# Gated cross-attention and LoRA-FFN block: an earlier GpSimd rstd for batch 0, and another PSUM half for the context sums of batch 2

### Which function is being tuned?

```python
t = Wt @ v;  p = Wp @ ctx;  g = Wg @ ctx          # (256 x 1024) per batch
att = sum over the rows and columns of a group of p * g   # 8 groups of 32 rows
y = Wz_grouped @ (att * t)
yn = (y - mean) * rsqrt(var + 1e-5)                # mean and var over a group
x = x + tanh(g_xattn) * (yn * gn_w + gn_b + v)
# FFN: layernorm, 1024x1024 base product, 8 experts of rank 16, top 2 of 8
h = layernorm(x)
x = x + tanh(g_ffn) * (h @ W_base.T + b_base + 2 * lora(h, router))
```

### What was edited?

GpSimd's list has the group rstd of batch 0 in front of the eight low parts of chunk 0 instead of behind five of them. The context sums of batch 2 go to the right half of bank 5, whose left half takes S of that batch for t = 1, instead of bank 3. TensorE therefore waits, before these sums, for the FFN results of batch 0 to be read for t = 0 only. VectorE's centring of S for batch 2 waits, for t = 0 too, until both halves of S have been scaled.

```diff
         def c_row_bank(b):
-            if early(b):
-                return bank[4 if b else 2][:, C:2 * C]
-            return bank[3 if is_batch(b, 2) else 2][:, 0:C]
+            if is_batch(b, 0, 1, 2):
+                return bank[(2, 4, 5)[b]][:, C:2 * C]
+            return bank[2][:, 0:C]
...
+            rstd_group(0)
             half_low(0, 0)
-            half_low(0, 1, 1)
-            rstd_group(0)
-            half_low(0, 1, KH - 1, 1)
+            half_low(0, 1)
             half_low(1, 0, 2)
             rstd_x(1)
...
             def center_s(b, t):
                 dve.wait_ge(c_row_done, count(1, b, 1))
-                dve.wait_ge(s_scaled_ready, count(T, b, t + 1))
+                dve.wait_ge(s_scaled_ready, count(T, b, T if is_batch(b, 2) else t + 1))
...
             first_chunk(1, 0)
-            pe.wait_ge(banks_read, banks_read_by(0, 1))
+            pe.wait_ge(banks_read, banks_read_by(0, 0))
             ctx_rows(2)
             next_gram(2)
```

### What does the profiler show before the change?

The page is one execution under the profiler, slowest core; times in us unless marked ns, Lnnn a source line. Parts: engine busy times, 40 slices in busy tenths (PEclk is TensorE's granted clock), DMA queues, the critical chain, the costliest instruction groups (busy, mean ns, idle before and its releaser), DMA issues.

```text
span 383.7 us, 6246 instructions
## 1 busy us (share of the span) xinstructions
PE 367.0 (96%) x2146; PEld 347.3 (91%) x2146; DVE 244.2 (64%) x722; ACT 169.9 (44%) x283; POOL 178.8 (47%) x114
## 2 busy tenths in 40 slices
PE   8995899985999999999999999999999999999996
PEld 8673689975999989999899999999899999999996
DVE  1374989896568775766767665767667664562501
ACT  1553768521373456452582346552583352043030
POOL 0129399327440686237740685336840583032511
PEclk9999699996999999999999999999999999999999
DMA  8999902211471346031831237031731301001102
GB/s 284 353 388 382 371 12 109 62 49 56 141 244 56 112 166 219 1 123 42 272 110 58 106 119 263 0 109 55 257 125 55 109 14 44 0 2 55 56 0 109
DMA packets 20867, 48.80 MB, mean 127 GB/s; under 512 B 2161, under 2 KB 6385, under 8 KB 20849
## 3 DMA queue, kind: packets, MB, share of 16 engines
q1 hardware_dynamic: 20528, 48.54, 36.0%
q10 hardware_dynamic: 320, 0.03, 0.1%
HBM read 40.18 MB, written 8.39 MB: 127 GB/s over the span
## 4 chain that ended last, share of the span: by engine, by line
PE 69%; POOL 11%; DVE 6%; DMA 4%; SPq 3%; ACT 3%; issue 3%; DVEq 0%; POOLq 0%; ACTq 0%
PE bank L1172 52%; PE bank L1182 8%; POOL w_ext_lo L509 6%; PE bank L1288 5%; PE bank L1258 3%; DMA w_ext_raw<-in_w_ext_t 3%; DVE x L933 1%; DVE x_stats L939 1%; POOL cd_lo L480 1%; ACT y L625 1%; PE bank L1228 1%; ACT w_ext_hi L665 1%; DMA out<-fin 1%; POOL x_rstd L469 1%; DVE x_stats L808 1%
## 5 line engine op out<-in xcount | busy, mean ns | idle before, releaser
L1172 PE MATMUL bank<-w_ext_hi,xt_hi 128*128 128x384 f32 (+1 forms) x384 | 132.1, 344 | 0.2 <-DVE xt_lo L953 0.2
L1172 PE MATMUL bank<-w_ext_lo,xt_hi 128*128 128x384 f32 (+1 forms) x384 | 129.3, 337 | 0.0
L1172 PE MATMUL bank<-w_ext_hi,xt_lo 128*128 128x384 f32 (+1 forms) x384 | 129.2, 336 | 0.0
L1172 PEld LDWEIGHTS bank<-w_ext_hi,xt_hi 128*128 128x128 f32 x384 | 72.4, 189 | 1.3 <-DVE xt_lo L953 0.5
L1172 PEld LDWEIGHTS bank<-w_ext_hi,xt_lo 128*128 128x128 f32 x384 | 72.2, 188 | 0.5 <-issue 0.2
L1172 PEld LDWEIGHTS bank<-w_ext_lo,xt_hi 128*128 128x128 f32 x384 | 72.1, 188 | 0.0
L503 POOL TENSOR_TENSOR fin<-fin,resid 128x1024 f32<-128x1024 f32 x15 | 35.9, 2394 | 33.0 <-ACT fin L651 19.8
L651 ACT ACTIVATE fin<-bank,fin_shift,fin_scale 128x384 f32<-128x384 f32 (+1 forms) x45 | 25.4, 633 | 40.1 <-PE bank L1288 25.7
L480 POOL TENSOR_TENSOR cd_lo<-cd_raw,cd_hi 128x1024 fp32r<-128x1024 f32 x10 | 23.8, 2402 | 25.9 <-ACT cd_hi L595 25.9
L625 ACT ACTIVATE y<-x,x_neg_mean 128x1024 f32<-128x1024 f32 x16 | 18.4, 1152 | 36.2 <-DVE x_var L946 35.5
L497 POOL TENSOR_TENSOR resid<-x,tf_bias 128x1024 f32<-128x1024 f32 x14 | 33.3, 2400 | 0.5
(11 more groups left out here) (140 smaller groups left out, 701.3 us busy)
## 6 DMA issues: line engine op xcount, KB each, us to landing
out<-fin SPq DMA_DIRECT2D x15, 512.0 KB, 3.0
cd_raw<-in_ctx_cols SPq DMA_DIRECT2D x14, 512.0 KB, 6.7
xd_raw<-in_x_cols SPq DMA_DIRECT2D x14, 512.0 KB, 7.5
cs_raw<-in_ctx SPq DMA_DIRECT2D x14, 512.0 KB, 5.0
x_w<-in_x SPq DMA_DIRECT2D x14, 512.0 KB, 3.3
w_ext_raw<-in_w_ext_t SPq DMA_DIRECT2D x4, 768.0 KB, 13.6
w_ext_raw<-in_w_ext_t SPq DMA_DIRECT2D x2, 784.0 KB, 12.8
cd_first<-in_ctx_cols SPq DMA_DIRECT2D x4, 256.0 KB, 4.2
```

The source lines that it names most:

```text
L1172: last = nc.tensor.matmul(dst, w_at(weights[a], k), m_at(moving[c], k), start=(k == 0 and (a, c) == PARTS[0]), stop=(k == steps - 1 and (a ...
```

### How fast was the old version?

| what | before |
|---|---|
| time, median of 3 runs | 385.32 us (384.88 to 385.51) |
| the profiled execution: its time, its span | 385.49 us, 383.7 us |
| TensorE busy | 367.0 us (96%) |
| VectorE busy | 244.2 us (64%) |
| ScalarE busy | 169.9 us (44%) |
| GpSimd busy | 178.8 us (47%) |
| granted TensorE clock, whole span | 0.981 |
| granted clock, 40.00 to 50.00 us | 0.76 |
| granted clock, 90.50 to 96.30 us | 0.53 |
| granted clock, 96.30 to 99.20 us | 1.00 |

### What was predicted before the run?

TensorE, busy 96% of the span, was taken to set the time, with two of its few long idle stretches removable: 385.3 - 5.7 (early rstd) - 7.1 (context sums) = 372.5 us, between 370.4 and 376.0.

### Did it help?

Run time went down by 3.0%.

| what | after |
|---|---|
| time, median of 4 runs | 373.23 us (372.70 to 373.73) |
| the kernel before, timed beside it | 385.10 us |
| ratio after to before | 0.9697 (0.9670 to 0.9725) |
| the profiled execution: its time, its span | 372.70 us, 370.9 us |
| TensorE busy | 361.9 us (98%) |

A forecast was written before the change was run, and what follows sets the result against it.

The forecast's parts named there:

- The first part: GpSimd's group rstd of batch 0 put ahead of the low parts: their stream, and TensorE behind it, 5.7 us earlier (5.4 to 6.1).
- the rstd 5.4 us sooner: VectorE's 5.47 us wait for GpSimd's rstd: rstd at about 28.1 us, the chain behind it about 5.4 us sooner.
- the stretch behind it 5.7: GpSimd's low parts of chunks 1 and 2, following ScalarE's high parts, and TensorE behind them: 5.4 to 6.1 us earlier.
- The second part: TensorE's 5.70 us wait before the context sums goes; the next product, begun at 100.04 us, gains 6.6 to 7.4: 7.1.
- VectorE's low part of the context becomes the bound: Product after the context sums and transposes: also needs VectorE's low part, ready at 92.64 us; TensorE's own work ends by 93.4.
- The longer wait of the centring costs nothing: VectorE's centring of S, batch 2: its longer wait adds no time, as both scalings follow ScalarE's reading.
- Both gains reach the end: Behind the second gain TensorE hardly idles, so 5.7 and 7.1 us both reach the kernel's end.
- The sum: Whole kernel: 385.3 - 5.7 - 7.1 = 372.5 us.
- the first term: The 5.7 us taken off for the early rstd, within 5.4 to 6.1 us.

### Why was the prediction right in time, and where its steps missed?

The main cause of the outcome: two waits of over 5 us were taken off the chain that sets the end, and they were independent. One was VectorE's for GpSimd's group rstd (5.47 us, now 0.59), the other TensorE's for the reading of the second half of the FFN's results ahead of the context sums (5.70 us, now gone). With GpSimd's early rstd alone the kernel took 380.12 us, with the context sums in bank 5 alone 378.18 us, against 384.60 us beside them; the ratios, 0.9873 and 0.9818, multiply to 0.9693, and both parts together gave 0.9697 (373.23 us).

- **The first part: the rstd 5.4 us sooner, the stretch behind it 5.7.** The mechanism held: the chain through VectorE's new residual, ScalarE's list and GpSimd's low parts moved together, and GpSimd's gap between the low parts of the large weight's first and second chunk shrank from 6.45 to 0.64 us. The size did not: the stretch from the group variance to TensorE's product behind the low parts became 4.79 us shorter in the changed kernel and 4.80 with the rstd alone. This is the term of the sum that was mis-sized. The prediction gave the rstd no more time than the 0.69 us of its old place, where VectorE stood still. In its new place it ran from 27.08 to 28.77 us beside VectorE's addition of the inputs (26.93 to 28.21) and took 1.69 us; so VectorE went on 4.88 us sooner and not 5.47. The Trainium skill ("SBUF — State Buffer", section "SBUF: two separate sides") says that VectorE, in an instruction with two SBUF inputs, and a GpSimd instruction that reads SBUF take one shared pair of ports in turn: whoever starts first has it for its whole instruction. The trace agrees: 0.56 us after VectorE's addition ended the `pow` was done. VectorE's second sum of the residual, now beside GpSimd's low parts, also took 2.04 us instead of 1.28, but that cost next to nothing (4.88 us there, 4.79 at the end of the stretch), as in the kernel before ScalarE's next step had stood 0.7 us longer behind TensorE's transposes. The size also depends on the execution: two other executions with the rstd in its old place took 39.14 and 38.23 us for this stretch, not the 39.64 of the profile before; against the 34.84 us with the early rstd that is a gain of 3.4 to 4.8 us.
- **The first part works through the lists, not through TensorE's clock.** The prediction counted the lists alone. With the rstd left in its old place and useless products put into TensorE's first idle stretch (5.45 us from 34.4 us on before), the clock stood at 1.00, and the kernel took 384.52 us, a ratio of 0.9979 (0.9949 to 1.0010). GpSimd's low parts of the second chunk came 0.7 us sooner, against 4.8 us with the early rstd. So it was the lists; the clock alone moved GpSimd by those 0.7 us, and no gain in time can be told from none.
- **The second part gains 7.1 us, more than the wait of 5.70.** It measured 7.28 us in the traces, made up of three things: the wait of 5.70 gone, 2.52 saved on the context sums and the products of S at full clock (8.71 to 6.19 us), and 1.10 lost to a new wait (0.80 us from the transposes to the next product became 1.90); the remaining 0.16 lies ahead of the sums. The clock's share was shown by itself: with the wait kept and only useless products put into it, the kernel took 383.19 us instead of 384.60. That share ran from 1.3 to 2.4 us in three profiled executions with the idle stretch. The Trainium skill ("TensorE: Matmul & The Clock Gate", Part 1) says that the number of half-speed products at a kernel's start varies from run to run; here the stretch at the lower clock, in the middle of the kernel, varied from 2.8 to 5.8 us. That this is why the context sums in bank 5 alone brought 6.4 us by the medians, and not 7.3, is not shown.
- **VectorE's low part of the context becomes the bound.** Right: it ended at 86.89 us and TensorE went on at 86.99, although the profile names "issue" for that wait. The reading of the second half, which this product still waits for, had ended at 84.74.
- **The longer wait of the centring costs nothing.** The traces bear it out, with a reason beside the one given: the centring began at 87.10 us behind VectorE's own shifts (86.80 to 87.02 us), while ScalarE had finished the second scaling at 86.53. No run tried this wait alone.
- **Both gains reach the end.** Right: 0.26 us of 12.07 was given back by the next batch, and nothing measurable after it.
- **The sum.** The forecast saving of 12.8 us came out as 11.9, with the first term 0.9 us too large and the second 0.2 too small in the traces; the kernel before was 0.2 us faster beside it than the forecast's 385.3. So 373.23 us stands against the forecast 372.5.

### What carries over to other kernels?

On an engine with a fixed list, ask what stands behind a short instruction that others wait for: 0.7 us of `pow` behind 5.9 us of other work held up VectorE, ScalarE, TensorE and GpSimd's own later work, and moving it cost 1.0 us, because a VectorE addition runs beside its new place. A wait of TensorE can have two prices, the wait (here 5.7 us) and the slower clock behind it (here 1.3 to 2.4 us); read both from the trace, and expect the second to vary. Before you count an instruction at its old duration in a new place, look at what VectorE does at that time.

### What did the runs show of the hardware that was not expected?

A VectorE instruction lasted here through many instructions of GpSimd, not just through one. In the kernel before with 22 useless products put into TensorE's first idle stretch (from 34.06 us), the profiled execution took 386.53 us itself, the longest of ten, and in it VectorE's addition of the inputs (1.28 us with GpSimd at rest) took 7.31 us. Its timelines, first GpSimd, then VectorE, then TensorE:

```profile
50.67 11.72 POOL L509 TENSOR_TENSOR w_ext_lo<-w_ext_raw,w_ext_hi 128x384 fp32r<-128x384 f32 x12
62.34 2.40 POOL L533 TENSOR_TENSOR b_up_lo<-b_up_raw,b_up_hi 128x1024 fp32r<-128x1024 f32 x1
67.50 0.70 POOL L485 TENSOR_TENSOR g_rstd<-g_var_eps,minus_half 128x2 f32<-128x2 f32 x1 [2.76 <-DVE g_var_eps L910]
```

```profile
58.51 7.31 DVE L829 SCALAR_TENSOR_TENSOR x_w<-cs_raw,tg,x_w 128x1024 f32<-128x1024 f32 x1
65.75 1.21 DVE L839 TENSOR_TENSOR resid<-x,tf_bias 128x1024 f32<-128x1024 f32 x1
66.88 0.28 DVE L993 TENSOR_TENSOR hct_lo<-bank,hct_hi 128x128 fp32r<-128x128 f32 x1
```

```profile
67.30 0.35 PE L1288 MATMUL bank<-b_up_hi,hct_hi 128*128 128x256 f32 x1 [1.51 <-DVE hct_lo L993]
```

GpSimd's twelve low parts took 11.72 us here and 13.66 us in the kernel before and after; VectorE's addition ended at 65.82 us, 1.08 us after GpSimd's whole run of low parts (64.74). GpSimd's stream was 2 us faster, and TensorE waited for VectorE instead, as if GpSimd had kept the shared ports from one instruction to the next. That the ports are the reason fits the durations but was not isolated by an experiment. In the other profiled executions that addition took 1.62 to 2.04 us (1.98 before, 1.62 after).
